# A gated graph network on one core: the prologue's scales, weight conversions and the order of the first four steps are rewritten

**Profiler page.** The page is one execution under the profiler, slowest core; times in us unless marked ns, Lnnn a source line. Parts: engine busy times, 40 slices in busy tenths (PEclk is TensorE's granted clock), DMA queues, the critical chain, the costliest instruction groups (busy, mean ns, idle before and its releaser), DMA issues.

```text
span 409.3 us, 6634 instructions
## 1 busy us (share of the span) xinstructions
PE 392.1 (96%) x2125; PEld 209.7 (51%) x2125; DVE 349.2 (85%) x644; ACT 305.2 (75%) x490; POOL 267.9 (65%) x240
## 2 busy tenths in 40 slices
PE   4779999999999999999999999999999999999993
PEld 3335555555555555555555555555555555555552
DVE  5999988887988888889898898988889778787877
ACT  4766787878877697878787777879786776776762
POOL 2645756566768768676767768777867845455644
PEclk9999999999999999999999999999999999999998
DMA  7753556546444727465753466374633353423253
GB/s 209 203 88 64 130 88 142 82 126 117 90 79 88 171 52 179 64 144 85 169 71 79 101 119 153 85 173 53 155 59 71 81 92 60 80 51 54 51 78 103
DMA packets 125135, 42.35 MB, mean 103 GB/s; under 512 B 99046, under 2 KB 125100, under 8 KB 125100
## 3 DMA queue, kind: packets, MB, share of 16 engines
q1 hardware_dynamic: 123680, 41.24, 49.4%
q10 hardware_dynamic: 1420, 0.69, 0.6%
HBM read 13.34 MB, written 4.19 MB: 43 GB/s over the span
## 4 chain that ended last, share of the span: by engine, by line
PE 69%; POOL 10%; issue 10%; DVE 7%; ACT 2%; DMA 1%; DVEq 0%; POOLq 0%
PE p_agg L390 13%; PE p_z L417 6%; PE p_z L416 6%; PE p_z L415 6%; PE p_r L415 6%; PE p_r L417 6%; PE p_r L416 6%; POOL zh L860 5%; POOL hT L852 4%; PE p_hn L416 3%; PE p_hn L417 3%; PE p_hn L415 3%; PE p_in L417 3%; PE p_in L415 3%; PE p_in L416 3%
## 5 line engine op out<-in xcount | busy, mean ns | idle before, releaser
L852 POOL TENSOR_TENSOR hT<-h,hT 128x512 f16<-128x512 f32 x77 | 89.0, 1156 | 114.0 <-ACT hT L545 114.0
L860 POOL TENSOR_TENSOR zh<-z,h 128x512 f32<-128x512 f32 (+1 forms) x81 | 111.8, 1381 | 3.0 <-ACT z L497 1.9
L390 PE MATMUL p_agg<-A,hN 128*128 128x256 f16 x640 | 82.9, 273 | 0.3 <-POOL hN L820 0.2
L538 ACT ACTIVATE agg<-p_agg 128x512 f16<-128x512 f32 x80 | 47.7, 596 | 38.0 <-PE p_agg L390 37.6
L390 PEld LDWEIGHTS p_agg<-A,hN 128*128 128x128 f16 x640 | 62.5, 98 | 25.0 <-POOL hN L820 0.7
L720 DVE TENSOR_TENSOR ru<-ru,p_in 128x512 f32<-128x512 f32 (+1 forms) x81 | 54.9, 679 | 23.2 <-PE p_in L417 23.1
L551 ACT ACTIVATE z<-p_z,bias_z,scales 128x512 f32<-128x512 f32 x79 | 61.4, 777 | 10.3 <-PE p_z L417 10.2
L532 ACT ACTIVATE ru<-p_r,bias_r,scales 128x512 f32<-128x512 f32 x80 | 60.8, 760 | 0.2 <-PE p_r L417 0.2
L784 DVE SCALAR_TENSOR_TENSOR ru<-p_hn,bias_hn,ru 128x512 f32<-128x512 f32 x80 | 59.3, 742 | 0.5 <-ACT ru L532 0.5
L679 DVE TENSOR_TENSOR agg<-p_agg,agg 128x512 f16<-128x512 f32 x80 | 54.4, 681 | 0.0
L545 ACT ACTIVATE hT<-h 128x512 f16<-128x512 f32 x77 | 48.1, 624 | 4.4 <-DVE h L711 2.0
(11 more groups left out here) (137 smaller groups left out, 772.5 us busy)
## 6 DMA issues: line engine op xcount, KB each, us to landing
adj_in<-in_adj SPq DMA_DIRECT2D x16, 512.0 KB, 4.2
xs<-in_x SPq DMA_DIRECT2D x14, 256.0 KB, 4.5
out<-adj_in SPq DMA_DIRECT2D x14, 256.0 KB, 2.5
hN<-hT SPq DMA_TRANSPOSE x77, 3.0
xs<-in_x SPq DMA_DIRECT2D x1, 512.0 KB, 3.8
h<-in_L_gnn_weight SPq DMA_DIRECT2D x1, 320.0 KB, 5.1
hT<-hN SPq DMA_TRANSPOSE x16, 3.1
out<-adj_in ACTq DMA_DIRECT2D x1, 256.0 KB, 2.4
```

Source lines behind the costliest of these rows:

```text
L390: t = nc.tensor.matmul(p_agg[w][:, b * N:(b + 1) * N], hN[:, pair, part, 2 * b + hf, :], A[:, pair, 2 * b + hf, :], start=(m == 0), stop=( ...
L852: nc.gpsimd.tensor_tensor(hT[:, pair, 1, :], h[:, pair, :], hT[:, pair, 0, :], ALU.subtract).then_inc(s_lo, 1)
L860: nc.gpsimd.tensor_tensor(zh[k % 2][:, cols], z[k % 2][:, cols], h[:, slot(k), cols], ALU.mult).then_inc(s_zh, 1)
```

**Starting point.**

| quantity | value |
|---|---|
| time, median of 3 (lowest to highest) | 411.21 us (410.91 to 411.24) |
| profiled execution: own time / span | 411.06 us / 409.3 us |
| TensorE busy | 392.1 us (96%) |
| VectorE busy | 349.2 us (85%) |
| ScalarE busy | 305.2 us (75%) |
| GpSimd busy | 267.9 us (65%) |
| TensorE busy in 80 to 400 us | 320.00 of 320.00 us |
| TensorE busy in 0 to 5 / 25 to 30 us | 0.00 / 3.06 of 5.00 us |

**Reference program.**

```python
h = jnp.maximum(_layernorm(x, axis=-1), 0.0)        # x (32, 256, 128)
A = (adj != 0)                                      # (32, 256, 256)
for l in range(5):
    m = jnp.einsum('bnd,de->bne', h, weight[l])     # weight (5, 128, 128)
    agg = jnp.einsum('bij,bid->bjd', A, m)
    # GRU cell: gi = agg @ w_ih.T + b_ih, gh = h @ w_hh.T + b_hh
    # r = sigmoid(i_r + h_r), z = sigmoid(i_z + h_z), n = tanh(i_n + r * h_n)
    h = (1 - z) * n + z * h
out = x + h * nodemask[..., None]
```

**Change tried.** The scales are formed on all partitions: a product with a broadcast operand puts the maxima in each partition, in place of a transpose, a chain on one partition, a broadcast product and a copy. The prologue is one `start()` per engine; steps begin at 0. Layer 0's weights are converted there; the others follow in later steps. In steps 0 to 3 TensorE takes the three products of the aggregate first, the products of the state after them, and the next aggregate's product before p_hn. The sum of the state's parts goes from VectorE to GpSimd in these steps, and layer norms of pairs 2 and 3 fall into steps 0 and 1.

```diff
-                    for i in range(3):
-                        t = nc.tensor.transpose(p_s[0:1, i * 128:(i + 1) * 128], w_max[:, i:i + 1], ident[:, :])
...
-                    nc.tensor.matmul(p_s[:, 384:387], ones_row[0:1, :], top[0:1, 0:3], start=True, stop=True
-                                     ).then_inc(s_pe_setup, 1)
...
+            def start():      # TensorE
...
+                pe.wait_ge(s_copied, 1)
+                pe.wait_ge(s_max, 1)
+                for i in range(3):
+                    t = nc.tensor.matmul(p_r[:, i * D:(i + 1) * D], w_max[:, i:i + 1].to_broadcast([128, 128]),
+                                         ident[:, :], start=True, stop=True)
+                t.then_inc(s_pe_setup, 1)
+                pe.wait_ge(s_small_in, 48)
+                nc.tensor.transpose(p_rows, rows[:, :], ident[0:70, 0:70]).then_inc(s_pe_setup, 1)
+                pe.wait_ge(s_copied, 2)
+                layer_weights(0)
+                aggregate(-1)
+                pe.wait_ge(s_copied, 3)
+                layer_weights(1)
+                layer_weights(2)
...
+                    if k < GP:
+                        wait(pe, s_agglo, k + 1)
+                        wait(pe, s_r, k)
+                        products(p_r, 0, V, (ahi, alo), True, False)
+                        wait(pe, s_u, k)
+                        products(p_in, 2, V, (ahi, alo), True, True).then_inc(s_pin, 1)
+                        wait(pe, s_z, k)
+                        products(p_z, 1, V, (ahi, alo), True, False)
+                        wait(pe, s_ht0, 16 * (pair + 1))
+                        products(p_r, 0, WT, (hi, lo), False, True).then_inc(s_pr, 1)
+                        aggregate(k)
+                        wait(pe, s_t, k)
+                        products(p_hn, 2, WT, (hi, lo), True, True).then_inc(s_phn, 1)
+                        products(p_z, 1, WT, (hi, lo), False, True).then_inc(s_pz, 1)
+                        if k >= 2:
+                            wait(pe, s_weights, k)
+                            layer_weights(k + 1)
+                        return
...
+            def start():      # ScalarE, after its weight loads
...
+                first_state(0, 0)
+                first_hi(0, 0)
+                act.wait_ge(s_scales, 1)
+                act.wait_ge(s_pe_setup, HH)
+                nc.scalar.activation(WT[:, 0, :], p_hn[:, 0:G3], ACT.Copy, scale=scales[:, 1:2]).then_inc(s_whi, 1)
+                layer_weights_hi(0)
+                nc.scalar.activation(wlT[:, 1:L, :].rearrange("p l d -> p (l d)"), p_z[:, :], ACT.Copy
+                                     ).then_inc(s_copied, 1)
+                aggregated_hi(-1)
+                first_state(1, 1)
+                first_hi(1, 1)
+                layer_weights_hi(1)
...
+                if k < GP - 2:      # ScalarE, after z of step k
+                    first_state(k + 2, k % 2)
+                    first_hi(k + 2, k % 2)
+                if 1 <= k < GP:
+                    layer_weights_hi(k + 1)
...
+            def start():      # VectorE
...
+                statistics(1, 1)
+                weight_scales()
+                adjacency_tile(0, 0)
+                moments_of(1, 1)
+                dve.wait_ge(s_whi, 1)
+                nc.vector.scalar_tensor_tensor(WT[:, 1, :], p_hn[:, 0:G3], scales[:, 1:2], WT[:, 0, :],
+                                               ALU.mult, ALU.subtract)
+                layer_weights_lo(0)
+                aggregated_lo(-1)
+                biases()
+                adjacency_tile(1, 1)
+                dve.wait_ge(s_x_in[1], 32)
+                statistics(2, 0)
+                moments_of(2, 0)
...
+                if k == 1:      # VectorE, after the sums of step k - 1
+                    dve.wait_ge(s_x_in[1], 32)
+                    statistics(3, 1)
+                    moments_of(3, 1)
+                if 1 <= k < GP - 1:
+                    adjacency_tile(k + 1, (k + 1) % 2)
...
+                aggregated_lo(k)
+                if 1 <= k < L:
+                    layer_weights_lo(k)
...
+            def first_sum(q):      # GpSimd
+
+                wait(pool, s_ht0, 16 * (q + 1))
+                nc.gpsimd.tensor_tensor(h[:, q, :], hT[:, q, 0, :], hT[:, q, 1, :], ALU.add).then_inc(s_h0, 1)
...
+            def start():
+
+                scale_shift(0, 0)
+                first_lo(0, 0)
+                scale_shift(1, 1)
+                first_lo(1, 1)
+                scale_shift(2, 0)
...
+                if k < GP:
+                    first_sum(k)      # GpSimd, between the low part of step k - 1 and zh
...
+                if k < GP - 2:
+                    first_lo(k + 2, k % 2)      # GpSimd, after zh
+                if k == 0:
+                    scale_shift(3, 1)
```

More of the change, by code:

```diff
@@ L21 @@
 GLAST = GSTEPS - GP
-PREP = 4
 DIRECT = 3
@@ L172, in gnn_program @@
         block = ctx.enter_context(nc.Block())
-        OWN_MAX, OWN_TOP = 1, 8
+        IH, WL0, WL, HH, MAX, ROWS, V_0 = range(1, 8)
         def wait(eng, s, count):
@@ L225, in first, with prepared @@
             return real(k) and k % GSTEPS < GP
[L227 to L233, removed]
+        def prepared(k, stage):
+            at = k - GP - stage
             if at >= 0 and at % GSTEPS < GSTEPS - GP and at % GP == 0 and at < STEPS - GSTEPS:
@@ L246, in run @@
         def run(eng, step):
-            for k in range(-PREP, STEPS + 3):
+            for k in range(STEPS + 3):
                 step(k)
@@ L270, in load_x, with first_features @@
                 sp.dma_start(xs[:, q, :, :], x_v[q]).then_inc(s_x_in[1], 16)
[L272 to L278, removed]
-            def step(k):
-                if k >= -1 and (p := prepared(k, 0)):
+            def first_features(q):
+                wait(sp, s_h0lo, q + 1)
+                wait(sp, s_ht0, 16 * q)
+                to_features(q).then_inc(s_ht0, 16)
+            def step(k):
+                if k < GP - 1:
+                    first_features(k + 1)
+                if k == 0:
+                    load_adj(3, 1)
+                    load_x(GP)
+                if p := prepared(k, 0):
                     load_adj(*p)
-                    if GP <= k < STEPS - GSTEPS - GP:
+                    if k < STEPS - GSTEPS - GP:
                         load_x(p[0] + 1)
-                first_parts(k)
+                if p := prepared(k, 3):
+                    first_features(p[0])
                 if split(k - 1):
@@ L313, in _ @@
             load_adj(1, 1)
+            first_features(0)
+            load_adj(2, 0)
             run(sp, step)
@@ L322, in _ @@
         def _(pe):
[L323 to L341, removed]
-                    for i in range(3):
-                        t = nc.tensor.transpose(p_s[0:1, i * 128:(i + 1) * 128], w_max[:, i:i + 1], ident[:, :])
[L344 to L347, removed]
-                                         ).then_inc(s_pe_setup, 1)
-                    pe.wait_ge(s_ones, 1)
-                    pe.wait_ge(s_dve_own, OWN_TOP)
-                    nc.tensor.matmul(p_s[:, 384:387], ones_row[0:1, :], top[0:1, 0:3], start=True, stop=True
[L352 to L362, removed]
@@ new lines, in layer_weights @@
+            def layer_weights(l):
+                nc.tensor.matmul(p_v[l], wlT[:, l, :], ihT[:, :], start=True, stop=True).then_inc(s_pe_setup, 1)
+            def start():
+                pe.wait_ge(s_ident, 1)
+                pe.wait_ge(s_w_in[0], 16)
+                for g in range(3):
+                    t = nc.tensor.transpose(p_r[:, g * D:(g + 1) * D], ih_raw[:, g, :], ident[:, :])
+                t.then_inc(s_pe_setup, 1)
+                pe.wait_ge(s_w_in[2], 16)
+                nc.tensor.transpose(p_in[:, 0:D], w_raw[:, 0, :], ident[:, :]).then_inc(s_pe_setup, 1)
+                for l in range(1, L):
+                    t = nc.tensor.transpose(p_z[:, (l - 1) * D:l * D], w_raw[:, l, :], ident[:, :])
+                t.then_inc(s_pe_setup, 1)
+                pe.wait_ge(s_w_in[1], 16)
+                for g in range(3):
+                    t = nc.tensor.transpose(p_hn[:, g * D:(g + 1) * D], hh_raw[:, g, :], ident[:, :])
+                t.then_inc(s_pe_setup, 1)
+                pe.wait_ge(s_copied, 1)
[3 more added lines that the diff above has]
+                                         ident[:, :], start=True, stop=True)
+                t.then_inc(s_pe_setup, 1)
+                pe.wait_ge(s_small_in, 48)
[6 more added lines that the diff above has]
+                layer_weights(2)
@@ L399, in step @@
                         last_state(i, o, c0, c1)
[L400 to L405, removed]
                 if real(k):
@@ L419, in step @@
                     V = VT[:, layer, :, :]
[L420 to L423, removed]
+                    if k < GSTEPS and k % GP == 0:
+                        wait(pe, s_weights, layer + 1)
+                    if k < GP:
[16 more added lines that the diff above has]
+                        return
```

(208 more changed lines are left out.)

110 lines of the change are left out of this document (14 added, 96 removed).

**Effect.** Change in run time: +0.50%.

The kernel after takes 413.31 us (413.02 to 414.83) against 411.24 us: ratio 1.0050, 95% interval 1.0038 to 1.0062. It is 0.5% slower, and the forecast was 410.9. Its profiled execution took 413.69 us, span 411.9 us.

What follows compares the result with a forecast made beforehand. TensorE was taken as the limit from step 4 on, so only step 4's start counted: 1.7 us gained at the front, given back in steps 0 to 3 (25.5 against 23.9), start 40.5 against 40.62; 410.9 us, range 409.1 to 412.7.

Steps and rivals of the forecast that it cites:

- the scales at about 11.1 us: Prologue: the scales, copied at 12.43 us before behind an adjacency tile, should stand at about 11.1 us.
- the first product on the aggregate at about 15.0 us: Start of step 0 on TensorE: first product on the aggregate at about 15.0 us instead of 16.72, a gain of 1.7.
- gave the gain back: Steps 0 to 3 on TensorE: 25.5 us in sum against 23.9 before, returning the 1.7 us gained at the front.
- 5.6 us at least: Steps 0 to 3: a step waits for p_hn, the sum after it and the low part, so 5.6 us at least.
- The way to slower: Steps 1 and 2: GpSimd runs 1.4 us later than placed, twice in part, giving 412.8 us; chance of slower 0.27.
- Step 4's product at 40.5: Step 4 on TensorE: the aggregate's first product starts at 40.5 us against 40.62 before, nothing to speak of gained.
- The fast bound: Steps 0 to 3: the loop holds its 5.6 us in each step, step 4 comes at 38.5, time 409.1 us.
- that floor: Steps 0 to 3: the least length of a step in the new order, 5.6 us.

**Why the prediction was wrong.**

The main cause. The change adds 2.07 us (413.31 against 411.24), and two costs that the forecast left out or made too small are as large as that. TensorE's clock was halved from about 14 to 17 us: filling the idle time ahead of it with unused transposes gave 412.13 us, 1.18 less. And TensorE waited for the first states of pairs 2 and 3: with that wait taken away as well (the two aggregates read zeros, so the result is no longer that of the network), the kernel took 411.21 us, 0.92 less, and was level with the kernel before (ratio 1.0000, 0.9990 to 1.0009). These two runs are from different chips; counted from the kernel before on each, the wait is worth 0.76 us. In the old order of products, both kernels on one chip, it is worth 0.90 (412.09 and 411.19 us).

Point by point:

- The forecast had the scales at about 11.1 us. They stood at 12.5 us in the profile after and at 11.7 with the idle time filled. In the first the layers' weights landed at 7.26 us, in the second at 6.42, as before (6.41). So the scales gained 0.9 us at an equal landing. They are 0.6 later than forecast, which is what the product that spreads the maxima takes more: 1.45 us, where the transposes took 0.85.
- The forecast had the first product on the aggregate at about 15.0 us. This step failed: it came at 17.23. With the idle time filled it came at 15.10, so the gain was sized rightly for a full clock; of the 2.13 us between the two, 0.85 is the later landing of the weights and 1.3 the clock. The forecast did not see that, with the product of the scales and a layer's product gone from 11.2 to 13.4 us, TensorE stands idle for 2.16 us. After that the granted clock is 0.50, the lower of the levels, 1.2 GHz; the first aggregate takes 1.58 in place of 1.03 us, and the products of layers 1 and 2, which stand ahead of step 0 on TensorE, 2.8 in place of 1.6. The Trainium skill's page "TensorE: Matmul & The Clock Gate", Part 1, states that an idle array runs at 1.2 GHz and one kept busy at 2.4 GHz. The trace agrees in that both levels stand there, 0.50 and 1.00; the fall is listed about 0.5 us after TensorE had started again.
- In steps 0 to 3 the forecast gave the gain back. This was right in kind. For the four steps it had 5.5, 6.2, 7.2 and 6.6 us, in sum 25.5; they took 5.7, 6.8, 7.4 and 6.5, in sum 26.4, where before they took 23.9. The largest miss, 0.6, is the second step, in which TensorE waited 0.90 us for the low part of pair 2.
- The forecast took a step in the new order to be 5.6 us at least, as the next step waits for p_hn, for the sum behind it and for the aggregate's low part. That loop is there: no step in the new order was under 5.7, and the second, third and fourth began with waits of 0.80, 0.80 and 0.15 us for the aggregate's low part. But it did not decide the time. At a full clock the old order gave 412.09 against 412.13 us, and without the wait for the states 411.19 against 411.21. Only at the half clock did the old order help (412.38 against 413.31). There TensorE waits for pair 1's low part in step 0 anyway (1.15 us with the idle time filled): in the old order the half clock made the first product on the aggregate 1.75 us later (17.16 against 15.41), and the next aggregate only 0.44 (18.46 against 18.02).
- The way to slower, GpSimd late and 412.8 us, had the direction and nearly the size, but for one of the two costs. The late states were there, 0.9 us; the clock was in no part of the forecast. The sum moved to GpSimd was the smaller part of the lateness: with it back on VectorE the wait in step 2 went from 1.01 to 0.79 us.
- The sums do not all close. Step 4's product at 40.5 against 40.62 gives 411.1 us, not 410.9. The fast bound puts it at 38.5, but 15.0 and four steps of 5.6 give 37.4; and the first step, at 5.5, is below that floor.

Why does the gain at the start bring nothing even at full clock and without the wait for the states? In the profile of the kernel with the idle time filled and the wait taken away, the first product on the aggregate comes at 15.47 us, 1.25 earlier than before, and the aggregate in step 4 at 42.61, 0.69 later. So this stretch takes 1.9 us more, and 1.3 of them are work that TensorE had done ahead of that product and now does behind it. Before, step 0's three products of p_r on the state stood ahead of it, between two waits, and one layer's product fell into steps 0 to 3:

```profile
15.35 0.38 PE L415 MATMUL p_r<-hT,WT 128*128 128x512 f16 x1 [1.02 <-DMA hT<-hN]
...
33.40 0.81 PE L361 MATMUL p_y<-h 128*128 128x384 f32 x2
```

In the kernel after, the three products come behind it, and two layers' products fall into these steps:

```profile
19.18 0.38 PE L402 MATMUL p_r<-hT,WT 128*128 128x512 f16 x1
...
36.18 0.81 PE L325 MATMUL p_s<-h 128*128 128x384 f32 x2
...
42.38 0.81 PE L325 MATMUL p_y<-h 128*128 128x384 f32 x2
```

By the starts, the three products take 0.64 us and a layer's product 0.65; the one at 42.38 stands in a stretch without any wait. The other 0.6 us is more idle time. A likely source, not shown by a run, is that the states are still made later: VectorE's statistics of pairs 2 and 3 ran at 12.50 and 16.57 us before, at 17.44 and 23.41 in the kernel after, and at 16.43 and 21.95 in the kernel without either cost. The shares are counted in the traces; no run moved the products or the statistics back alone.

Left open: the clock and the late states are shown by kernels that fill or leave out work, not by a better order of it. The one try to make the states earlier (pair 2 in the prologue, pair 3 in step 0: 415.86 us, and 414.92 in the old order) failed by a wait of its own: ScalarE stood 2.04 and 1.84 us for the shift from GpSimd. That the clock and the states add up so exactly to 2.07 us is by medians that scatter by 0.3.

**What to carry to other kernels.**

Before counting a shorter prologue as a gain, list what the first steps after it need from each engine: work pushed behind the new start comes back as a wait, or, on the engine that sets the time, as its own length. Products that look like ballast on TensorE ahead of a start may be what keeps its clock up, so ask of each idle stretch that a change opens what clock the next products will get. Compare orders within a step by a mark outside of it; intervals between marks that have themselves moved mislead.

**What the runs showed of the hardware.**

- After 2.16 us of idle TensorE in the kernel after, the granted clock was 0.50 from 14 to 17 us, although TensorE was busy again. Nine unused transposes in that idle time kept it at 1.00. An idle time of 1.02 us in the kernel before (up to 15.35 us) left it at 1.00, and so did one of 1.17 us in the kernel with the filling and without the wait.
- The listed clock does not show every such loss: with the sum back on VectorE the first aggregate took 1.86 us (1.03 at full pace), yet the profile lists 1.00 there:

```profile
12.57 1.86 PE L385 MATMUL p_agg<-A,hN 128*128 128x256 f16 x8 [1.45 <-DVE A L728]
```

```profile
12.00:13.00 1.00, 0.43 (x3) 0.34 (x4) 0.97 (x8) 1.00 (x3) 0.00 (x0) 1.00 1.30 150
13.00:14.00 1.00, 1.00 (x6) 0.68 (x5) 1.00 (x2) 0.27 (x1) 0.94 (x1) 1.00 0.76 149
```

- Nor does it show the slow start: in the kernel before a layer's product (128x384) took 1.49 us at 8.81 us, where the clock is listed as 1.00, and 0.81 at 13.52.

```profile
8.81 1.49 PE L347 MATMUL p_agg<-h 128*128 128x384 f32 x2
...
13.52 0.81 PE L404 MATMUL p_s<-h 128*128 128x384 f32 x2
```

- The load of the layers' weights (320 KB), issued at 1.25 us in each profile, landed between 6.2 and 7.3 us, and what hangs on it moved along.
